# Attention slots with the scores issued one slot ahead, and a prologue without the second sequence's key tiles

## What was changed

Scores: TensorE issues the scores of slot j+1 inside slot j, between the two halves of the output projection of slot j-2; slot 0's scores come at the end of the prologue. The gathers of keys and values move from one slot ahead to two. In a slot the query projections come before the output projection, and ScalarE's evictions follow in that order.

Prologue: the four key tiles of the second sequence are no longer normalised and transposed there. They have buffers of their own and are normalised and transposed in slots 0 to 2, two per slot; the second sequence's keys are made in slots 3 to 5 (before: 0 to 3) and its values in slots 6 to 9 (before: 4 to 7). The first norms are done in a row on VectorE, ScalarE and GpSimd; query tiles 2 to 5 are gathered into the key buffers without waiting, tiles 2 and 3 ahead of the loads of `Wv`, and tile 6 ahead of the loads of `Wp`. The key gathers of slots 0 and 1 are issued before the values are stored. The prologue quantises 11 chunks instead of 13; the other two go to the slots.

```diff
-NPRO = 13
+NPRO = 11
 def more_fills(j):
-    if j < 4:
-        return [("kt", 1, 2 * j), ("kt", 1, 2 * j + 1)]
-    if j < 8:
-        return [("v", 1, j - 4, 0), ("v", 1, j - 4, 1)]
+    if 3 <= j < 6:
+        return [("kt", 1, hp) for hp in range(3 * (j - 3), min(HP, 3 * (j - 2)))]
+    if 6 <= j < 10:
+        return [("v", 1, j - 6, 0), ("v", 1, j - 6, 1)]
     return []
+def more_keys(j):
+    return [("k", 4 + 2 * j), ("k", 5 + 2 * j)] if j < 2 else []
...
+def norm_bufs(e):                       # the second sequence's key tiles: own statistics, own xnk
+    if e not in PREV:
+        t = lnk[e[1] - 4]
+        return t[:, 0:14], t[:, 14:18], xnk[e[1] - 4]
+    i = RING.index(e) % 2
+    return lnst[i][:], lnr[i][:], xn[i]
...
 # GpSimd, prologue (tail)
-for i in range(4, NKT):
-    norm_scale(("k", i))
-norm_scale(("q", 4))
-norm_scale(("q", 5))
 pool.wait_ge(kv_ix.h, 3)
 pool.wait_ge(z_st.h, 96)
 pool.wait_ge(kt_st.h, 16)
+gather_k(0)
+gather_k(1)
+norm_scale(("q", 4))
+for i in range(4, NKT):
+    gather_x(("k", i))
+gather_x(("q", 6))
 for i in range(3):
     pool.wait_ge(v_st[i].h, 16 * len(range(i, 8, 3)))
-gather_kv(0)
+gather_v(0)
+gather_v(1)
+norm_scale(("q", 5))
 pool.wait_ge(fill_pe.h, FILL[("v", 0, 3, 1)] + 1)
 for c in range(NKC):
     ld_wp.inc(pool.dma_start(out=Wp_sb[:, c, :], in_=Wproj[128 * c:128 * (c + 1), :]), 16)
-gather_x(("q", 6))
 # GpSimd, slot j
-pool.wait_ge(s_max.h, j + 1)
 if j >= 1:
     pool.wait_ge(pv_pe.h, j)
-gather_kv(j + 1)
+gather_k(j + 2)
+gather_v(j + 2)
...
 # TensorE
 for i in range(4):
     turn_x(("k", i))
-for hp in range(HP):
+for hp in range(2):
     keys(0, hp)
 turn_x(("q", 0))
 turn_x(("q", 1))
+for hp in range(2, HP):
+    keys(0, hp)
 for f in range(4):
     queries(0, f)
+turn_x(("q", 2))
+turn_x(("q", 3))
 for kt in range(4):
     values(0, kt, 0)
     values(0, kt, 1)
-turn_x(("q", 2))
-turn_x(("q", 3))
-for i in range(4, NKT):
-    turn_x(("k", i))
+scores(0)
 for j in range(NTT + 1):
-    if j < NTT:
-        scores(j)
     if j >= 1:
         weigh(j - 1)
     if j + 4 < NTT:
         turn_x(("q", j + 4))
-    if j >= 2:
-        project(j - 2, 0)
-        project(j - 2, 1)
     pair = j // 2 + 1
     if pair < NT:
         queries(pair, 2 * (j % 2))
         queries(pair, 2 * (j % 2) + 1)
+    if j >= 2:
+        project(j - 2, 0)
+    if j + 1 < NTT:
+        scores(j + 1)
+    if j >= 2:
+        project(j - 2, 1)
     for e in more_fills(j):
...
     if j >= 1:
+        for e in more_keys(j - 1):
+            turn_x(e)
         turn_a(j - 1)
 # VectorE
-behind = {0: [0], 1: [1], 2: [2, 3], 3: [4], 4: [5], 5: [6], 6: [7],
-          8: [8], 9: [9], 10: [10], 11: [11], 12: [12, 13]}
+behind = {1: [0, 1, 2, 3], 2: [4, 5], 4: [6, 7], 6: [8], 7: [9]}
...
     if j + 6 < NTT:
         norm_aggr(("q", j + 6))
+    for e in more_keys(j):
+        norm_stats(e)
+        norm_aggr(e)
```

More of the change, by code:

```diff
@@ L49 @@
 NKT = 8
+def more_keys(j):
+    return [("k", 4 + 2 * j), ("k", 5 + 2 * j)] if j < 2 else []
 def norm_order():
-    order = [("k", i) for i in range(4)] + [("q", j) for j in range(4)]
-    order += [("k", i) for i in range(4, NKT)] + [("q", j) for j in range(4, NTT)]
+    order = [("k", i) for i in range(4)] + [("q", j) for j in range(6)]
+    for j in range(NTT - 6):
+        order += [("q", j + 6)] + more_keys(j)
     return {e: n for n, e in enumerate(order)}
@@ L60 @@
 NORMED = list(NORM)
+RING = [e for e in NORMED if not (e[0] == "k" and e[1] >= 4)]
+PREV = {e: RING[n - 2] if n >= 2 else None for n, e in enumerate(RING)}
 CHUNKS = []
@@ L94, in fill_order @@
     for j in range(NTT + 2):
-        if j >= 2:
-            order += [("p", j - 2, oc) for oc in range(2)]
         pair = j // 2 + 1
@@ L99, in fill_order @@
             order += [("q", pair, 2 * (j % 2) + i) for i in range(2)]
+        if j >= 2:
+            order += [("p", j - 2, oc) for oc in range(2)]
         order += more_fills(j)
@@ L104, in turn_order @@
 def turn_order():
-    order = NORMED[0:NKT + 4]
+    order = NORMED[0:8]
     for j in range(NTT + 1):
@@ L110, in turn_order @@
         if j >= 1:
+            order += more_keys(j - 1)
             order.append(("a", j - 1))
@@ L191, in build_nc @@
     xgk = [rz.place(f"xgk{i}", [128, D], F32) for i in range(NKT)]
+    xnk = [nc.alloc_sbuf_tensor_at(f"xnk{i}", [128, D], BF16, offset=O_W0 + 4096 * (4 + i)) for i in range(4)]
     ktst = rz.place("ktst", [128, NSEG, HP, 64], BF16)
@@ L241, in build_nc @@
     lnr = [rr.place(f"lnr{i}", [128, 4], F32) for i in range(2)]
+    lnk = [rr.place(f"lnk{i}", [128, 18], F32) for i in range(4)]
     smax = rr.place("smax", [128, 16], F32)
@@ L341, in raw_x, with raw_there @@
         def raw_x(e):
-            return xgk[e[1]] if e[0] == "k" else xg[e[1] % 2]
+            if e[0] == "k":
+                return xgk[e[1] % 4]
+            return xgk[e[1] + 2] if 2 <= e[1] < 6 else xg[e[1] % 2]
+        def raw_there(e):
+            if e[0] == "k":
+                return xk_ld[e[1] % 4], 16 * (e[1] // 4 + 1)
+            if 2 <= e[1] < 6:
+                return xk_ld[e[1] + 2], 16
+            return xg_ld[e[1] % 2], 16 * (e[1] // 2 + 1 - (2 if e[1] >= 6 else 0))
+        def norm_bufs(e):
[4 more added lines that the diff above has]
+            return lnst[i][:], lnr[i][:], xn[i]
         def value_store(seq, kt, oc):
@@ L370, in _ @@
                             if b == NWD:
-                                sync.wait_ge(ln_ap.h, NKT + 4)
+                                sync.wait_ge(turn_pe.h, TURN[("k", 7)] + 1)
                                 sync.wait_ge(kt_st.h, 32)
@@ L451, in gather_x @@
                         col = 20 * (t // 4) + 16 + t % 4
-                        xk_ld[t].inc(pool.indirect_dma_start(
-                            xgk[t][:], None, xin[:, :], IndirectOffsetOnAxis(xidx[:, col:col + 1], 0)), 16)
+                        if t >= 4:
+                            pool.wait_ge(ln_ap.h, NORM[("k", t - 4)] + 1)
                     else:
@@ L456, in gather_x, with gather_k @@
                         col = 20 * (q // NT) + q % NT
[L457 to L462, removed]
+                        if q >= 6:
+                            pool.wait_ge(ln_ap.h, NORM[("q", q - 2 if q >= 8 else q - 6)] + 1)
+                    raw_there(e)[0].inc(pool.indirect_dma_start(
+                        raw_x(e)[:], None, xin[:, :], IndirectOffsetOnAxis(xidx[:, col:col + 1], 0)), 16)
+                def gather_k(j):
                     seq, jj = j // NT, j % NT
@@ L465, in gather_kv @@
                         pool.wait_ge(s_pe.h, j - 1)
-                    if j >= 3:
-                        pool.wait_ge(pv_pe.h, j - 2)
                     for half in range(2):
@@ L471, in gather_kv, with gather_v @@
                             IndirectOffsetOnAxis(kgi[:, 2 * jj + half:2 * jj + half + 1], 0)), 16)
+                def gather_v(j):
+                    seq, jj = j // NT, j % NT
+                    if j >= 3:
+                        pool.wait_ge(pv_pe.h, j - 2)
                     v_ld[j % 3].inc(pool.indirect_dma_start(
@@ L478, in norm_scale @@
                     n = NORM[e]
-                    mv, o = lnst[n % 2], lnr[n % 2]
+                    mv, o, _ = norm_bufs(e)
                     pool.wait_ge(ln_ag.h, n + 1)
-                    if n >= 2:
-                        pool.wait_ge(ln_ap.h, n - 1)
+                    if PREV.get(e):
+                        pool.wait_ge(ln_ap.h, NORM[PREV[e]] + 1)
                     ln_e.inc(pool.tensor_scalar(o[:, 2:3], mv[:, 13:14], 1e-5, None, ALU.add))
@@ L498, in x_scale, with load_wk @@
                     x_rs.inc(pool.tensor_scalar(o[:, 1:2], mv[:, 12:13], o[:, 0:1], -1.0, ALU.mult, ALU.mult))
-                for c in range(NKC):
+                def load_wk(c):
                     ld_wk.inc(pool.dma_start(out=Wk_sb[:, c, :], in_=Wqkv[128 * c:128 * (c + 1), D:2 * D]), 16)
+                for c in range(4):
+                    load_wk(c)
                 pool.wait_ge(ix_ok.h, 2)
@@ L504, in _ @@
                     gather_x(("k", i))
+                for c in range(4, NKC):
+                    load_wk(c)
                 gather_x(("q", 0))
@@ L508, in _ @@
                 ld_row.inc(pool.dma_start(out=rows[2:4, :], in_=bvp[:, :]), 16)
+                norm_scale(("k", 0))
+                norm_scale(("k", 1))
+                norm_scale(("k", 2))
                 for c in range(NKC):
                     ld_wq.inc(pool.dma_start(out=Wq_sb[:, c, :], in_=Wqkv[128 * c:128 * (c + 1), 0:D]), 16)
-                norm_scale(("k", 0))
-                norm_scale(("k", 1))
+                norm_scale(("k", 3))
+                gather_x(("q", 2))
+                gather_x(("q", 3))
+                norm_scale(("q", 0))
+                norm_scale(("q", 1))
                 for c in range(NKC):
                     ld_wv.inc(pool.dma_start(out=Wv_sb[:, c, :], in_=Wqkv[128 * c:128 * (c + 1), 2 * D:3 * D]), 16)
```

(145 more changed lines are left out.)

## What the kernel has to compute

```python
xn = layernorm(x)                                   # eps 1e-5, no affine
x  = x + attention(xn, Wqkv, bqkv, Wproj, bproj, mapping) + ffn(xn, w_gate, w_up, w_down)

# attention: 16 heads of 64; queries in blocks of 64 rows, taken in the order of `mapping`
mrm  = mapping[arange(M).reshape(nb, 64)]
key_pos = (mrm // 256)[:, :, None] * 256 + arange(0, 256, 4)   # 64 keys of one segment, masked beyond M
idx0 = where(key_pos[:, 0, :] < M, mapping[clip(key_pos[:, 0, :], 0, M - 1)], 0)
scores = einsum(q[:, :, mrm, :] * D**-0.5, k[:, :, idx0, :])   # then masked
sexp = exp(scores - max(scores)); out = (sexp @ v[idx0]) / (1e-6 + sum(sexp))
return out.reshape(B, M, dim) @ Wproj + bproj

# ffn: both operands of each product go through fp4_quant_dequant (blocks of 16 along the last axis:
# largest magnitude, scale, round to an FP4 grid, scale back)
gate = fp4_linear(xn, w_gate); y = fp4_linear(xn, w_up)
return fp4_linear(silu(gate) * y, w_down)
```

## Where the time went without the edit

| what | before |
|---|---|
| device time, median of 3 (lowest to highest) | 1570.09 us (1563.69 to 1601.5) |
| profiled execution: its time; span of its slowest core | 1569.09 us; 1567.4 us |
| busy over the span: PE, DVE, ACT, POOL | 1345.0, 1178.4, 863.3, 371.0 us |
| 80 to 120 us: PE, DVE, ACT busy; granted clock; DMA share | 22.62, 28.46, 19.71 us; 0.82; 0.69 |
| 120 to 160 us: the same | 13.41, 19.07, 22.09 us; 0.59; 0.52 |
| 320 to 360 us: the same | 28.42, 37.98, 29.15 us; 0.94; 0.91 |
| 440 to 480 us: the same | 24.59, 32.09, 25.66 us; 0.89; 1.05 |
| first maximum of scores (DVE, slot 0) | starts at 147.75 us |
| VectorE's six operations of one chunk, means added (1.19 + 0.19 + 0.54 + 1.17 + 0.41 + 1.17) | 4.67 us |

### Its profile

One profiled execution on the slowest core, in us unless ns is written; L12 is line 12 of the kernel. 1 busy time (PEld: TensorE's weight loads), 2 busy tenths in 40 slices (PEclk: granted clock), 3 DMA queues, 4 the chain that ended last, 5 costly groups with the idle time before them and its releaser, 6 DMA issues.

```text
span 1567.4 us, 26954 instructions; the slowest of 8 cores (1544.7 to 1567.4 us)
## 1 busy us (share of the span) xinstructions
PE 1345.0 (86%) x9169; PEld 705.2 (45%) x9169; DVE 1178.4 (75%) x1504; ACT 863.3 (55%) x1114; POOL 371.0 (24%) x421
## 2 busy tenths in 40 slices
PE   0652698877786786979999999999999999999997
PEld 0332355554454453434444444444444444444443
DVE  4465678898897988558777777787777777877765
ACT  2545467776676755535555545545555555455542
POOL 5214344444454511011111111111111111111100
PEclk9986799998998998989999999999999999999999
DMA  9965676887998886765544535545446354454443
GB/s 202 219 199 105 166 241 186 225 215 188 205 188 212 219 203 128 159 138 122 116 113 102 114 101 113 113 102 115 113 102 116 100 112 112 101 113 116 89 88 95
DMA packets 253374, 225.96 MB, mean 144 GB/s; under 512 B 202932, under 2 KB 208692, under 8 KB 253240
## 3 DMA queue, kind: packets, MB, share of 16 engines
q1 hardware_dynamic: 222272, 139.49, 38.1%
q0 software_dynamic: 20640, 63.06, 19.6%
q10 hardware_dynamic: 10328, 21.70, 3.9%
HBM read 139.76 MB, written 44.08 MB: 117 GB/s over the span
## 4 chain that ended last, share of the span: by engine, by line
PE 61%; DMA 11%; issue 10%; ACT 8%; DVE 5%; SPq 3%; POOL 1%; ACTq 1%; DVEq 0%; POOLq 0%
PE acc L786 19%; PE psPV L767 18%; PE psS L758 13%; PE psT L758 5%; DMA wrow<-wu 3%; DMA xg<-xin,xidx 3%; PE acc L638 2%; SPq L405 2%; ACT wki L797 2%; DMA wrow<-wg 2%; ACT xn L809 1%; DMA xgk<-xin,xidx 1%; PE acc L692 1%; ACT po L882 1%; PE acc L624 1%
## 5 line engine op out<-in xcount | busy, mean ns | idle before, releaser
L767 PE MATMUL psPV<-wuT,xqT 128*128 128x512 bf16 (+1 forms) x1536 | 335.6, 361 | 0.0
L786 PE MATMUL acc<-wdT,hqT 128*128 128x512 bf16 x1408 | 316.7, 381 | 16.2 <-DMA hqT<-hc 14.5
L758 PE MATMUL psS<-wgT,xqT 128*128 128x512 bf16 x1024 | 241.9, 379 | 0.0
L767 PEld LDWEIGHTS psPV<-wuT,xqT 128*128 128x128 bf16 x1536 | 150.3, 98 | 153.9
L786 PEld LDWEIGHTS acc<-wdT,hqT 128*128 128x128 bf16 x1408 | 138.1, 98 | 178.4 <-issue 20.8
L638 PE MATMUL acc<-xnT,Wq_sb 128*128 128x256 bf16 x1024 | 137.1, 300 | 81.7 <-ACT po L882 68.3
L1032 ACT COPY su<-psPV 128x512 f32<-128x512 f32 (+1 forms) x192 | 105.7, 551 | 153.5 <-PE psPV L767 151.0
L569 POOL DMA_DIRECT2D pp<-xin x32 | 33.0, 1031 | 631.8 <-DMA pp<-partial_dram 631.6
L638 PEld LDWEIGHTS acc<-xnT,Wq_sb 128*128 128x128 bf16 x1024 | 108.1, 108 | 116.1 <-issue 94.7
L758 PEld LDWEIGHTS psS<-wgT,xqT 128*128 128x128 bf16 x1024 | 100.1, 98 | 120.3
L1010 ACT ACTIVATE hki<-sg 128x1408 int16<-128x1408 f32 x64 | 87.7, 1370 | 92.9 <-DVE sg L1315 92.9
(11 more groups left out here) (102 smaller groups left out, 1989.0 us busy)
## 6 DMA issues: line engine op xcount, KB each, us to landing
partial_dram<-po ACTq DMA_DIRECT2D x32, 512.0 KB, 5.9
xb<-xin SPq DMA_DIRECT2D x32, 512.0 KB, 4.1
pp<-partial_dram SPq DMA_DIRECT2D x32, 512.0 KB, 3.9
pp<-xin POOLq DMA_DIRECT2D x32, 512.0 KB, 5.9
out<-pp SPq DMA_DIRECT2D x32, 512.0 KB, 2.6
wrow<-wg SPq DMA_DIRECT2D x22, 512.0 KB
wrow<-wu SPq DMA_DIRECT2D x22, 512.0 KB
wrow<-wd SPq DMA_DIRECT2D x16, 512.0 KB
```

The lines of the kernel that those rows point to most:

```text
L758: m = pe.matmul(psG[g % 3][:, 0:iw], xqT[t % 2][:, k, :], wgT[half][:, k, i0:i0 + iw], start=(k == 0), stop=(k == NKC - 1))
L767: m = pe.matmul(psV[g % 3][:, 0:iw], xqT[t % 2][:, k, :], wuT[half][:, k, i0:i0 + iw], start=(k == 0), stop=(k == NKC - 1))
L786: m = pe.matmul(psD[oc], hqT[u % 3][:, k, :], wdT[:, HB * half + k, 512 * oc:512 * (oc + 1)], start=(half == 0 and k == 0), stop=(half == ...
```

## Forecast, written ahead of the run

VectorE was taken to set the pace in the slots, and a series of latencies the prologue. 39 - 13 + 18 = 44 us less gave 1526 us, moved to 1530 us, 1508 to 1556 in 8 of 10 cases.

## Measured

The edit cost 1.7% of the run time.

The changed kernel takes 1592.03 us in the median of 4 runs (1590.82 to 1600.49); the kernel before, run beside it, 1578.62 us. The ratio is 1.0172, 95% interval 1.0102 to 1.0242: slower, by about 27 us by this ratio, which leaves open whether it is more than 2%. Runs in the chip's slower state (here 1587.16 and 1601.5 us of the kernel before) are left out of every ratio and of the medians in the sections behind this one. Against the kernel before as it ran beside the experiments, 1571.98 us in the median of 20 runs, the changed kernel is 20 us slower.

What follows compares the result with a forecast made beforehand.

Steps and rivals of the forecast that it cites:

- Slot 1 earlier by 39 us: Prologue: without the removed transposes, norms and two slow gathers, slot 1's maximum comes at about 133 us instead of 172.5.
- 4 us aside for loads in the first slots: First slots: they run while Wp and the gathers load, so the forecast moves from 1526 to 1530 us.
- Scores a slot ahead, 18 us: Slots: most of VectorE's 36 us of waits for scores go, about half become waits for chunks; 18 us gained.
- Work added to the slots, 13 us: Slots: two chunks at 4.67 us and four key norms at about 1.5 us on VectorE, partly overlapped, cost 13 us.
- The other side named in the prediction: End of the slots: the weight stream, not VectorE, sets it; last chunk stays, time about 1572 us; no separate chance given.
- the feed-forward part stays: Behind the first 612 us: the feed-forward part should stay as it is, about 955 us.

## Looking back

### Why the prediction was wrong

Forecast were 1530 us, 40 us less than the 1570 us of the kernel before; measured were 1592 us, a ratio of 1.0172. The sum was 39 us from the prologue, less 13 us for the work that came to the slots, plus 18 us from scores computed a slot ahead: 44 us, of which 4 were taken back as the first slots would run while `Wp` and gathers load. Two things failed: a cost of over 20 us that was not in the sum turned the gain into a loss, and even without that cost only 3 to 5 us of the gain were there.

**What made the kernel slower was not in the sum: the order of projections and evictions.** The change puts the query projections ahead of the output projection in each slot, on TensorE and in ScalarE's evictions, and sets the quantisation of a weight chunk between the two halves of the output projection. The prediction took this for a mere order. But both projections share two PSUM banks. Before, TensorE filled them with the output projection while ScalarE was at its other work. ScalarE then found both halves ready (0.6 us of waiting for them in all), emptied them, and quantised a chunk while TensorE made the queries; its largest wait for TensorE in the slots, for queries, was 26.3 us in all. TensorE stood for a bank then too, 68.3 us from 112 to 620, but no chunk on ScalarE stood behind that, and VectorE waited 9.5 us for chunks from ScalarE in the same stretch. After, TensorE fills both banks with queries and then stands for a bank (3.58 us in the slot at 320 us), and ScalarE, having given the bank free, stands for the projection into it (3.24 us there, 78.7 us from 112 to 620). The chunk sits behind that wait on ScalarE, and VectorE, which sets the pace, waits 87.6 us for it. This swap put by itself into the kernel before cost 41 us (1612.8 against 1572.0 us, ratio 1.0263). Taken out of the changed kernel, it gave 23 us by the medians (1592.0 to 1568.6), and some 32 by the two kernels' ratios to the kernel before (1.0172 and 0.9969). The quantisation moved ahead of the two evictions, with all else as changed, gave 21 us (1571.1).

In about half of the slots the clock makes the wait longer. In the slot at 320 us the granted clock was 1.00 in the queries, and 0.55 in the 3.5 us after TensorE had stood 3.58 us, so close to the lower of its two levels, 1.2 GHz; the eight matmuls of the projection's first half took 3.47 us, where 1.89 us is their length at a granted clock of 1.00. But three slots later TensorE stood 3.58 us again, and the clock stayed at 1.00. TensorE's timeline there, and the windows of the changed kernel (length, busy times of PE, PEld, DVE, ACT and POOL, granted clock, DMA share, GB/s):

```profile
373.46 0.38 PE L732 MATMUL acc<-rows,sel 128*128 128x512 bf16 x1 [3.58 <-ACT QT L913]
373.67 1.89 PE L735 MATMUL acc<-Wp_sb,atT 128*128 128x512 bf16 x8
```

```profile
320.00:324.00 4.00, 3.39 (x32) 2.78 (x29) 4.00 (x6) 3.17 (x3) 2.16 (x2) 1.00 1.07 186
324.00:327.00 3.00, 0.03 (x1) 0.06 (x2) 3.00 (x7) 2.95 (x6) 1.99 (x1) 1.00 0.53 198
327.00:330.50 3.50, 3.50 (x10) 1.28 (x11) 3.50 (x5) 0.56 (x2) 0.00 (x0) 0.55 0.87 120
373.00:376.00 3.00, 2.54 (x19) 1.09 (x23) 3.00 (x4) 1.34 (x4) 0.33 (x1) 1.00 0.74 118
```

The Trainium skill, page "TensorE: Matmul & The Clock Gate", section "HAM oscillation — how this bites in real kernels", describes a loop in which a wait in each turn lets the clock fall, so that every burst then starts slow. This trace agrees in part, 0.55 behind the wait at 320 us, but 1.00 behind the one at 373 us.

From 240 to 580 us the first half of the projection took 2.55 to 3.62 us in 10 of 22 slots and 1.89 in the others, 13 us more in all; in the kernel before only one half was slow (3.33 us), and the queries were, in 5 slots, by 9 us in all. The mean granted clock from 175 to 605 us was 0.94 in both kernels, so the change did not lower it: slow stretches came to stand where ScalarE waits. With the swap put by itself into the kernel before it was 0.89, and 28 us went to slow halves of the projection in the same stretch; that may be why the swap cost more there. How much of the loss is the clock and how much the order without it, no run separates.

**Slot 1 earlier by 39 us: right at slot 1, and not kept.** It came 36.5 us earlier (135.94 for 172.48). Removed was the gather of query tile 6 behind the loads of `Wp`; the prediction set 4 us aside for loads in the first slots and did not ask which gather would stand there next. Tile 7's was now the first behind those loads. It took 18.9 us, VectorE waited 10.4 us for it, and the lead at slot 2 was 27.3 us. With tile 7 also gathered ahead of `Wp`, in a kernel with the prologue part alone, the time fell from 1565.3 to 1553.8 us; as these ran on different chips, the ratios to the kernel before, 0.9967 and 0.9907, say it better: 9 us. The Trainium skill, page "DMA: Bandwidth & Descriptors", section "Two DMAs through the same engine are not ordered", says that within one queue of one DMA engine descriptors start in order. The gather's length behind `Wp`, and the wait gone ahead of it, agree with that, though no run separates this order from the load on the DMA engines, busy at a share of 1.06 from 130 to 150 us.

**Scores a slot ahead, 18 us: mis-sized, 0.** The wait for scores did go (36.0 to 3.9 us from 175 to 605). The prediction had half of it come back as waits for weight chunks; these vanished as well (17.4 to 1.3). Both came back, and more, as a wait for ScalarE's half of the chunk. Even with the output projection ahead of the queries again, the kernel with scores ahead took 1568.6 us and the one without 1565.3: 26.4 us less waiting for scores, 32.6 us more for ScalarE.

**Work added to the slots, 13 us: not contradicted, and not measured by itself.** With the prologue part alone, the 30 slots from the second to the last took 469.1 us against 440.3 before, 29 us more, which all but ate the 35 us of the prologue. With tile 7 early as well they took 458.6 us, 18 us more. That remainder holds the added chunks and norms and whatever else the move did; it was not taken apart.

**The other side named in the prediction**, that the weight stream's transfers would hold the end of the slots, was not what happened: VectorE waited 1.3 us for chunks to arrive from 175 to 605 us. The forecast that the feed-forward part stays was right (954.7 and 957.4 us).

So the prologue alone gives about 5 us as it was changed (ratio 0.9967), and about 15 us with one more gather moved (0.9907); the new slot order takes more than that.

### What to carry to other kernels

Where two engines in program order pass tiles through the same two banks, look at what the evicting engine finds when it arrives. Here a projection computed while ScalarE was elsewhere cost it 0.6 us of waiting, and one that could start only when ScalarE had been there cost it 78.7 us, with the next chunk behind it. What stands behind the wait counts for more than the wait: with the chunk moved ahead of it, 73.2 us of waiting remained and the loss was gone. An order of instructions is a term of the sum, and it is read from the timelines of both engines in one slot, not from busy shares. When a transfer is taken out from behind a bulk load, ask which transfer now stands first behind it; here it took back 9 us.

### What the runs showed that was not expected

ScalarE was busy for only 324.7 of the 508 us from 112 to 620 us in the changed kernel, VectorE for 393.7, and yet it was a wait on ScalarE that held VectorE up: the engine with the more slack set the pace through its order. And some of the waits grew by the clock: behind 3.58 us of standing TensorE's granted clock was 0.55 in one slot, and eight matmuls took 3.47 us instead of 1.89, while behind a stand of the same length in another it was 1.00.
